# Two slots in each row of sums, one for each pair of columns of a group

## The chip, the cores and the metric

The kernel runs on one core of a Trainium2 chip. The metric is the time of one execution in microseconds (us) on the device, the median of several runs. In the profile the engines are PE (matrix multiply; PEld is its weight load), DVE (vector), ACT (scalar functions), POOL (GpSimd, which here does little but issue gathers and scatters with a list of rows) and SP (which issues the plain transfers). Transfers run on 16 DMA engines that all issuers share; what SP issues goes through the hardware queue q1, what POOL issues through the software queue q0.

## The reference

A graph network of four layers on 100000 nodes with 32 features and 25000 edges. Each layer is `x = x + layer(max(layernorm(x), 0))`:

```
layer 0:  msg = sum of 4 taps of h[dst] by a spline kernel; softmax over the edges of each src; out[src] += share * msg
layer 1:  v = MLP(h[src], h[dst], edge_attr);   out = max over edges with this dst, and h
layer 2:  nei = segment_sum(gate * msg, dst);   curr = h[src of the last edge into this node] @ W
          in_deg = segment_sum(1, dst);         out = relu(where(in_deg > 0, nei + curr, 0))
layer 3:  c = relu(gcn_conv(h));                gcn_conv: segment_sum(h[src] @ W * dinv[src] * dinv[dst], dst) + own term + b
          s = segment_sum((c[src] - c[dst])**2, src);   out = tanh(s / max(count, 1))
```

The edges come sorted by dst. The output is x of all nodes.

## The kernel before

Edges are laid out as 128 partitions by T = 196 columns; partition p holds edges 196p to 196p + 195. A **group** is G = 4 neighbouring columns, 512 edges; there are NG = 49 groups. Within a group the columns 0 and 1 are one **pair**, 2 and 3 the other.

State for nodes lies in tables in HBM: `softmax`, `maxes`, `sums`, `square_sums`. A row of `softmax`, `maxes` or `sums` has two parts of F + 1 = 33 (or 34) floats. In `sums`, part 0 is layer 2's sum of messages with the in-degree in column F, part 1 the sum of the convolution. A row is 2 x 33 floats, 264 B. The tables have NT = 100352 rows.

The stages follow each other, each a block in which all five engines run their own loop over the groups:

- `first_layer` (layer 0).
- `second_layer` (layer 1, the maxima stage): a group's edges read the running maxima of their node (`gather_state`), merge (DVE, `e_new`), and write them back (`scatter_state`), pair by pair, since one pair may hit the rows of the other. POOL's order in `chain` is: gather pair 0, two gathers for a later group, wait `merged`, scatter pair 0, two more gathers, wait for the scatter, gather pair 1, and so on. SP clears 2048 rows of `sums` and of `square_sums` for each group (`clear_rows`), issued after the group's keys as soon as DVE has read the keys before.
- `third_layer` (layer 2, the messages stage): computes messages and adds them to part 0 of `sums`.
- `conv_edges`: reads part 0 of `sums` for src, finishes x, and adds to part 1 of `sums`.
- `square_edges`: reads part 1 for src and the whole row for dst, and adds squared differences to `square_sums`.
- `last_layer`: tanh of the mean over all nodes.

Equal nodes within one column are summed by a matrix product with a 0/1 matrix (`same`, from the keys in DVE's `equal_keys`), and `cross` does the same for the two columns of a pair, so that within a pair only one row of each node is written and the others go to waste rows. Between pairs there is no such merge: adds to one row in flight at the same time could lose one. Therefore `gather_and_add`, used in the last three edge stages, lets POOL wait for `landed` before each pair of adds. Between the pairs of a group it issues half of the gathers for a later group (`ahead`).

In the convolution and squares stages the loops also carry **chunks of nodes** (`AllNodes`, KB = 24 nodes a partition, 3072 nodes): for each node layers 0, 1 and 2 are put together. A chunk takes three turns (stage 0, 1, 2), one behind each edge group: 16 chunks in the convolution, 17 in the squares. SP's queue has, in order of the program: keys of a group, then in stage 1 the load of x and `softmax` for the next chunk; in stage 2 the store of the chunk (it waits for DVE's `done`) and then the loads of `maxes` and `sums` for the next one; then the keys of the next group. A wait in SP's program holds up all that stands behind it.

ACT copies a group's sums from PSUM to `part` (`e_part`, two buffers), and waits before that until the adds that read the buffer have landed.

## Time and profile before

| | us |
|---|---|
| median of 3 runs | 5157.29 |
| lowest, highest | 5155.14, 5162.35 |
| the profiled execution | 5152.53 |
| its span | 5150.8 |
| POOL busy | 3622.7 (70%) |
| DVE busy | 2858.0 (55%) |
| PE, PEld, ACT busy | 1951.3, 1291.6, 1200.9 |

The profile is of one execution. Busy time counts instructions that work; the gap between two of them is idle time, with what ended it named behind an arrow. An arrow to "issue" means that the engine waited for nothing that the profile shows. The stages start near 130, 1330, 2420, 3320, 4068 and 5030 us.

### The profile page before, as it was taken

How to read it: one execution, taken by the hardware profiler on the slowest of the kernel's cores; microseconds unless marked ns; L12 is line 12 of the kernel's file. 1: busy time of each engine (PE TensorE's matmuls, PEld its weight loads, DVE VectorE, ACT ScalarE, POOL GpSimd, SP SyncE). 2: the span in 40 equal slices, each digit the busy share in tenths (PEclk: the TensorE clock that was granted, in tenths of full speed). 3: DMA queues.
4: the chain of work that ended last, by engine and by line, in shares of the span. 5: the costliest groups of instructions: out<-in, count | busy, mean ns of one | idle time of the engine just before them, and what ended most of it. 6: DMA issues, size and time to landing. Idle time of an engine off the chain costs nothing. (4 is left out here: it accounts for less than half of the span.)

```text
span 5150.8 us, 31557 instructions
## 1 busy us (share of the span) xinstructions
PE 1951.3 (38%) x6434; PEld 1291.6 (25%) x6434; DVE 2858.0 (55%) x7972; ACT 1200.9 (23%) x2584; POOL 3622.7 (70%) x3172
## 2 busy tenths in 40 slices
PE   1655555554122122221766656433333223222320
PEld 0222222222111111111433333322232222222220
DVE  4666665664344444443766666565666455555555
ACT  0222222221122222221222222222222122222222
POOL 6566666653677777775777777677777688888874
PEclk8777777776555555555666666655555555555555
DMA  6111111110333332331333333344444343434338
GB/s 253 48 43 49 43 43 49 43 42 25 84 84 85 84 84 74 84 84 47 50 51 48 48 48 48 51 94 94 94 88 86 66 88 71 82 71 88 71 69 315
DMA packets 389501, 395.08 MB, mean 77 GB/s; under 512 B 248521, under 2 KB 281210, under 8 KB 389306
## 3 DMA queue, kind: packets, MB, share of 16 engines
q1 hardware_dynamic: 223098, 322.91, 19.9%
q0 software_dynamic: 166208, 70.15, 13.1%
q14 instruction: 143, 1.17, 0.1%
q8 instruction: 52, 0.85, 0.1%
HBM read 255.97 MB, written 136.83 MB: 76 GB/s over the span
## 5 line engine op out<-in xcount | busy, mean ns | idle before, releaser
L1248 POOL DMA_INDIRECT sums<-e_part,sum_at x392 | 656.3, 1674 | 183.2 <-issue 113.7
L1381 PE MATMUL e_psB<-e_WB,e_hT 128*128 128x512 f32 x392 | 328.6, 935 | 293.3 <-DVE e_prod L1443 293.3
L1223 PE MATMUL e_psV<-e_V,e_same 128*128 128x33 f32 x1176 | 278.7, 349 | 400.0 <-ACT e_part L1930 361.1
L1248 POOL DMA_INDIRECT square_sums<-e_part,square_at x196 | 332.6, 1697 | 77.7 <-issue 57.4
L1223 PEld LDWEIGHTS e_psV<-e_V,e_same 128*128 128x128 f32 x1176 | 251.9, 276 | 464.0 <-issue 339.0
L496 POOL DMA_INDIRECT softmax<-e_new,softmax_at x196 | 194.4, 992 | 213.3 <-DVE e_new L720 161.8
L992 DVE TENSOR_TENSOR e_new<-e_old,kept 128x66 f32<-128x66 f32 x98 | 22.9, 234 | 564.0 <-DMA e_old<-maxes,max_at 563.8
L284 PE MATMUL e_psT<-ident,H 128*128 128x128 f32 x98 | 33.7, 447 | 781.5 <-ACT H L277 781.5
L284 PE MATMUL e_psT<-ident,e_h 128*128 128x128 f32 x294 | 104.7, 422 | 583.8 <-ACT e_h L1768 256.4
L589 PE MATMUL e_psX<-e_WB,e_hT 128*128 128x425 f32 x392 | 283.5, 818 | 88.9 <-DVE e_prod L728 64.1
L491 POOL DMA_INDIRECT e_old<-softmax,softmax_at x196 | 190.0, 969 | 168.3 <-DMA softmax<-e_new,softmax_at 99.3
L890 POOL DMA_INDIRECT maxes<-e_new,max_at x196 | 195.1, 996 | 141.6 <-DVE e_new L992 97.0
L1754 POOL DMA_INDIRECT e_R<-sums,src_half x196 | 211.9, 1081 | 87.0 <-issue 40.5
L1901 POOL DMA_INDIRECT e_CS<-sums,src_half x196 | 218.2, 1113 | 68.8 <-issue 48.5
L255 ACT ACTIVATE e_sq<-e_diff 128x256 f32<-128x256 f32 x147 | 61.2, 416 | 855.2 <-DVE e_diff L250 855.2
L482 POOL DMA_INDIRECT X<-in_x_dram,node_src x196 | 208.2, 1062 | 61.1 <-issue 58.8
L885 POOL DMA_INDIRECT e_old<-maxes,max_at x196 | 191.8, 979 | 79.7 <-issue 62.1
L1340 POOL DMA_INDIRECT e_MX<-maxes,node_src x196 | 191.7, 978 | 71.9 <-issue 46.3
L879 POOL DMA_INDIRECT e_ST<-softmax,node_src x196 | 192.6, 982 | 69.1 <-issue 57.3
L1903 POOL DMA_INDIRECT e_RD<-sums,node_dst x196 | 198.5, 1013 | 59.7 <-issue 48.5
L482 POOL DMA_INDIRECT X<-in_x_dram,node_dst x196 | 193.7, 988 | 59.7 <-issue 59.7
L1340 POOL DMA_INDIRECT e_MX<-maxes,node_dst x196 | 190.3, 971 | 59.7 <-issue 54.9
(300 smaller groups left out, 7000.2 us busy)
## 6 DMA issues: line engine op xcount, KB each, us to landing
H<-softmax SPq DMA_DIRECT2D x33, 816.0 KB, 5.0
softmax<-H SPq DMA_DIRECT2D x1, 26656.0 KB, 74.7
H<-maxes SPq DMA_DIRECT2D x33, 792.0 KB, 5.7
maxes<-zeros SPq DMA_DIRECT2D x49, 528.0 KB, 4.6
sums<-zeros SPq DMA_DIRECT2D x49, 528.0 KB
e_keys<-keyT_src SPq DMA_DIRECT2D x98, 256.0 KB, 3.7
e_keys<-keyT_dst SPq DMA_DIRECT2D x98, 256.0 KB, 3.7
d_S<-square_sums SPq DMA_DIRECT2D x17, 792.0 KB, 8.8
```

The source lines that it names most:

```text
L482: nc.gpsimd.indirect_dma_start(out=M.X[:, side, c, :], out_offset=None, in_=t["x"], in_offset=rows_at(M.node[("src", "dst")[side]], c)).th ...
L496: nc.gpsimd.indirect_dma_start(out=halves(M.softmax), out_offset=rows_at(M.softmax_at, G * g + j), in_=new[j // 2][:, j % 2, :], in_offset ...
L589: nc.tensor.matmul(psX[j % 2][0][:, 0:cut], hT[:, 1, :], w[:, 0:cut], start=True, stop=True)
L879: nc.gpsimd.indirect_dma_start(out=ST[u][:, j, :, :].rearrange("p k w -> p (k w)"), out_offset=None, in_=M.softmax, in_offset=rows_at(M.no ...
L890: nc.gpsimd.indirect_dma_start(out=halves(M.maxes), out_offset=rows_at(M.max_at, G * g + j), in_=new[j // 2][:, j % 2, :], in_offset=None) ...
L1223: last = nc.tensor.matmul(psV[:, j, :], same[:, j, :], V[:, j, 0:width], start=True, stop=not first)
L1248: nc.gpsimd.indirect_dma_start(out=sums, out_offset=rows_at(at, G * g + j), in_=part[g % 2][:, j, :], in_offset=None, compute_op=ALU.add). ...
L1340: return nc.gpsimd.indirect_dma_start(out=MX[u][:, j, :, :].rearrange("p k w -> p (k w)"), out_offset=None, in_=M.maxes, in_offset=rows_at ...
L1381: nc.tensor.matmul(psB[j % 2][:, :, :].rearrange("p f b -> p (f b)"), hT[:, 0, :], WB2[:, j, :, :].rearrange("p f b -> p (f b)"), start=Tr ...
L1754: return nc.gpsimd.indirect_dma_start(out=R[u][:, j, :], out_offset=None, in_=halves(M.sums), in_offset=rows_at(M.src_half[0], G * g + j))
L1901: return nc.gpsimd.indirect_dma_start(out=CS[u][:, j, :], out_offset=None, in_=halves(M.sums), in_offset=rows_at(M.src_half[1], G * g + j))
L1903: return nc.gpsimd.indirect_dma_start(out=RD[u][:, j - G, :, :].rearrange("p k w -> p (k w)"), out_offset=None, in_=M.sums, in_offset=rows ...
```

## The change

Each row of `sums` gets four parts of 33 floats, 528 B: layer 2 in parts 0 and 1, the convolution in parts 2 and 3. Columns 0 and 1 of each group add to the first of the two (`pair_of` = 0), columns 2 and 3 to the second. So the two pairs of a group never add to one place, and in `third_layer` and `conv_edges` (`by_pair` True) the second pair of adds no longer waits for the first. `square_sums` keeps one part, and `square_edges` keeps the wait. `landed` becomes two semaphores, one a pair; the first pair waits for both pairs of the group before. Readers add the two parts: one more DVE operation in an edge group of the convolution (`rel`), two in one of the squares (`RS`, `conv_src`), one in a chunk of nodes. Gathers and loads of these rows bring twice the bytes, and the clear writes twice.

```diff
@@ Memory
-        self.sums = table("sums", [NT, 2 * (F + 1)])
+        self.sums = table("sums", [NT, 4 * (F + 1)])
@@ clear_rows
-        sp.dma_start(tab[bass.ds(P * CR * g, P * CR), :].rearrange("(p r) w -> p (r w)", p=P),
-                     M.zeros[:, 0:CR * tab.shape[1]]).then_inc(cleared, 16)
+        turns = 2 if CR * tab.shape[1] > M.zeros.shape[1] else 1
+        sp.dma_start(tab[bass.ds(P * CR * g, P * CR), :].rearrange("(p a r) w -> p a (r w)", p=P, a=turns),
+                     along(M.zeros[:, 0:CR // turns * tab.shape[1]], turns)).then_inc(cleared, 16)
@@ second_layer, the rows of the sums
+                    s.done(nc.vector.scalar_tensor_tensor(again[:, :], moved[:, :], 4.0, M.pair_of[:, :], ALU.mult, ALU.add))
+                    s.sync()
                     for n in range(2):
-                        s.done(nc.vector.tensor_scalar(M.sum_at[n][:, :], moved[:, :], 2.0, float(n), ALU.mult, ALU.add))
+                        s.done(nc.vector.tensor_scalar(M.sum_at[n][:, :], again[:, :], float(2 * n), None, ALU.add))
@@ gather_and_add
         ahead(0, wanted // 2)
-        wait(pool, landed, 16 * G * g)
-        pool.nop(nofuse=True)
-        pool.wait_ge(part_ready, g + 1)
-        pool.nop(nofuse=True)
-        for j in range(G):
-            if j == 2:
+        for k in range(2):
+            if k:
                 ahead(wanted // 2, wanted)
-                pool.wait_ge(landed, 16 * (G * g + j))
+            for q in range(2):
+                wait(pool, landed[q], 32 * (g + (k > q and not by_pair)))
+            pool.nop(nofuse=True)
+            if k == 0:
+                pool.wait_ge(part_ready, g + 1)
                 pool.nop(nofuse=True)
-            nc.gpsimd.indirect_dma_start(out=sums, out_offset=rows_at(at, G * g + j), in_=part[g % 2][:, j, :],
-                                         in_offset=None, compute_op=ALU.add).then_inc(landed, 16)
+            for j in (2 * k, 2 * k + 1):
+                nc.gpsimd.indirect_dma_start(out=sums, out_offset=rows_at(at, G * g + j), in_=part[g % 2][:, j, :],
+                                             in_offset=None, compute_op=ALU.add).then_inc(landed[k], 16)
@@ AllNodes
-        sp.dma_start(self.R[:, :, 0, :], self.rows(self.M.sums, c)[:, :, 0:F + 1]).then_inc(self.r_in, 16)
+        sp.dma_start(self.R[:, :, :, :].rearrange("p k q w -> p k (q w)"), self.rows(self.M.sums, c)[:, :, 0:2 * (F + 1)]).then_inc(self.r_in, 16)
...
-            s.sync()
             dve.wait_ge(self.r_in, 16 * (c + 1))
+            s.done(nc.vector.tensor_tensor(R[:, :, 0, 0:F], R[:, :, 0, 0:F], R[:, :, 1, 0:F], ALU.add))
+            s.sync()
@@ conv_edges
-                s.done(nc.vector.scalar_tensor_tensor(x, R[u][:, :, 0:F], 0.0, x, ALU.max, ALU.add))
+                wait(dve, droot_ready, g)
+                nc.vector.tensor_tensor(rel[:, :, :], R[u][:, :, 0:W], R[u][:, :, W:2 * W], ALU.add).then_inc(rel_ready, 1)
+                dve.wait_ge(rel_ready, g + 1)
+                s.done(nc.vector.scalar_tensor_tensor(x, rel[:, :, 0:F], 0.0, x, ALU.max, ALU.add))
@@ square_edges
-                s.done(nc.vector.scalar_tensor_tensor(x, RD[u][:, :, 0, 0:F], 0.0, x, ALU.max, ALU.add))
+                wait(dve, droot_ready, g)
+                pairs = RD[u][:, :, :, :].rearrange("p g (k two) w -> p g two k w", two=2)
+                nc.vector.tensor_tensor(RS[:, :, :, :], pairs[:, :, 0, :, :], pairs[:, :, 1, :, :], ALU.add).then_inc(sums_in, 1)
+                s.done(nc.vector.tensor_tensor(conv_src[:, :, :], CS[u][:, :, 0, 0:F], CS[u][:, :, 1, 0:F], ALU.add))
+                dve.wait_ge(sums_in, g + 1)
+                s.done(nc.vector.scalar_tensor_tensor(x, RS[:, :, 0, 0:F], 0.0, x, ALU.max, ALU.add))
```

ACT's square root of the degree (`droot`) reads `rel` or `RS` in place of the gathered rows. The chunk's result `Y` gets a buffer of its own, `nY`.

In the SP queue of `second_layer` one group stands so, before:

```order
L857 DMA e_attr<-in_edge_attr_dram 112x128 [waits e1_attr_free]
L858 DMA e_attr<-in_edge_attr_dram 15x128
L861 DMA e_attr<-in_edge_attr_dram 1x128
L224 DMA e_keys_src<-keyT_src 128x512 [waits e1_keys_free]
L224 DMA e_keys_dst<-keyT_dst 128x512
L219 DMA sums<-zeros 128x1056
L219 DMA square_sums<-zeros 128x528
```

and after the change:

```order
L866 DMA e_attr<-in_edge_attr_dram 112x128 [waits e1_attr_free]
L867 DMA e_attr<-in_edge_attr_dram 15x128
L870 DMA e_attr<-in_edge_attr_dram 1x128
L230 DMA e_keys_src<-keyT_src 128x512 [waits e1_keys_free]
L230 DMA e_keys_dst<-keyT_dst 128x512
L225 DMA sums<-zeros 256x1x1056
L225 DMA square_sums<-zeros 128x528
```

The order is the same; the clear of `sums` has 256 pieces of 1056 floats in place of 128.

On DVE in the convolution stage the end of a chunk (stage 2) and the start of the next edge group stand so, before (a semaphore's name may be that of an earlier stage that used it; `kept` and `H` hold the chunk's buffers):

```order
L1655 TENSOR_TENSOR kept<-H,kept 128x768 [waits e3_n_steps]
L1659 SCALAR_TENSOR_TENSOR kept<-kept 128x768 [waits e3_n_stored,e3_n_r_in,e3_n_steps]
L1813 SCALAR_TENSOR_TENSOR X<-e_R,X 128x128 [waits e3_n_done,e3_x_in0]
L248 TENSOR_REDUCE e_total<-X 128x4 [waits e3_dve_steps]
L250 SCALAR_TENSOR_TENSOR e_diff<-X,e_total 128x128 [waits e3_dve_steps]
```

and after:

```order
L1671 TENSOR_TENSOR kept<-H,kept 128x768 [waits e3_n_steps]
L1673 TENSOR_TENSOR kept<-kept 128x24x32 [waits e3_n_r_in]
L1676 SCALAR_TENSOR_TENSOR e_nY<-kept 128x768 [waits e3_n_steps]
L1834 TENSOR_TENSOR e_rel<-e_R 128x132 [waits e3_n_done,e3_droot_ready,e3_x_in0]
L1836 SCALAR_TENSOR_TENSOR X<-e_rel,X 128x128 [waits e3_rel_ready]
L254 TENSOR_REDUCE e_total<-X 128x4 [waits e3_dve_steps]
L256 SCALAR_TENSOR_TENSOR e_diff<-X,e_total 128x128 [waits e3_dve_steps]
```

Two operations are new: the add of the chunk's two parts (L1673), ahead of the one that lets SP store the chunk, and the add of the group's two parts (L1834).

## Rows read from the trace of the kernel before

**Rows 1.** Windows by stage: length, busy us (instructions) of PE, PEld, DVE, ACT, POOL

```profile
1330.00:2420.00 1090.00, 234.69 (x921) 187.47 (x920) 469.94 (x2357) 234.69 (x385) 748.65 (x763) 0.51 0.29 79
2420.00:3320.00 900.00, 544.67 (x1764) 337.04 (x1764) 581.62 (x1428) 233.45 (x440) 700.99 (x588) 0.65 0.31 48
3320.00:4068.00 748.00, 244.76 (x1023) 203.32 (x1023) 436.72 (x957) 182.60 (x471) 549.22 (x393) 0.53 0.45 87
4068.00:5030.00 962.00, 265.66 (x1041) 224.43 (x1041) 531.63 (x1228) 226.88 (x580) 749.32 (x588) 0.52 0.39 78
```

**Rows 2.** Waits of POOL in the messages stage, 2420 to 3320: us, times, longest

```profile
POOL sums L1248 <- DMA sums<-e_part,sum_at: 9.1, 4, 2.3
```

**Rows 3.** Waits in the convolution stage, 3320 to 4068: us, times, longest

```profile
DVE e_cross L1215 <- DMA e_keys<-keyT_dst: 160.7, 31, 10.1
POOL sums L1248 <- DMA sums<-e_part,sum_at: 54.0, 22, 3.9
POOL e_R L1754 <- DVE e_V L1829: 26.9, 17, 4.2
```

**Rows 4.** Timeline of one cycle of the convolution: start, duration, engine, operation, [idle before]

```profile
3703.78 0.29 DVE L1828 TENSOR_TENSOR H<-e_psR,e_factor 128x128 f32<-128x128 f32 x1 [2.42 <-PE e_psR L1795]
...
3714.71 0.43 DVE L1215 TENSOR_TENSOR e_cross<-e_keys,key_dst 128x256 f32<-128x256 f32 x1 [0.70 <-DMA e_keys<-keyT_dst]
...
3722.82 0.96 DVE L1659 SCALAR_TENSOR_TENSOR kept<-kept 128x768 f32<-128x768 f32 x1
...
3733.28 1.62 POOL L1248 DMA_INDIRECT sums<-e_part,sum_at  x1 [2.24 <-DMA sums<-e_part,sum_at]
3734.52 0.43 DVE L1215 TENSOR_TENSOR e_cross<-e_keys,key_dst 128x256 f32<-128x256 f32 x1 [9.66 <-DMA e_keys<-keyT_dst]
...
3738.48 1.02 POOL L1754 DMA_INDIRECT e_R<-sums,src_half  x1 [1.48 <-DVE e_V L1829]
```

**Rows 5.** Timeline of POOL, the last pair of adds of the convolution

```profile
4062.44 1.54 POOL L1248 DMA_INDIRECT sums<-e_part,sum_at  x1 [2.27 <-DMA sums<-e_part,sum_at]
```

**Rows 6.** Timeline of one group of the maxima stage

```profile
1725.23 0.43 SPq L219 DMA_DIRECT2D sums<-zeros  x1
...
1726.73 0.95 POOL L885 DMA_INDIRECT e_old<-maxes,max_at  x1 [0.30 <-issue]
...
1727.98 1.04 POOL L885 DMA_INDIRECT e_old<-maxes,max_at  x1 [0.30 <-issue]
...
1732.75 0.23 DVE L992 TENSOR_TENSOR e_new<-e_old,kept 128x66 f32<-128x66 f32 x1 [3.64 <-DMA e_old<-maxes,max_at]
...
1733.77 0.99 POOL L890 DMA_INDIRECT maxes<-e_new,max_at  x1 [2.23 <-DVE e_new L992]
...
1740.96 0.95 POOL L885 DMA_INDIRECT e_old<-maxes,max_at  x1 [0.30 <-issue]
...
1743.51 0.23 DVE L992 TENSOR_TENSOR e_new<-e_old,kept 128x66 f32<-128x66 f32 x1 [9.17 <-DMA e_old<-maxes,max_at]
```

**Rows 7.** Waits of POOL over the whole span: us, times, longest

```profile
POOL maxes L890 <- DVE e_new L992: 97.0, 52, 2.6
```

**Rows 8.** DMA queues from 1728.5 to 1729.7: packets, MB, share of 16 engines

```profile
q1 hardware_dynamic: 161, 0.50, 103.2%
```

**Rows 9.** DMA queues from 3729.75 to 3731.25, within a load of sums

```profile
q1 hardware_dynamic: 1790, 0.24, 112.4%
q0 software_dynamic: 182, 0.02, 26.9%
```

**Rows 10.** The page's groups of instructions: count, busy us, mean ns, idle before

```profile
L1903 POOL DMA_INDIRECT e_RD<-sums,node_dst x196 | 198.5, 1013 | 59.7 <-issue 48.5
```

**Rows 11.** Timeline of one group of the squares stage

```profile
4517.66 0.28 ACT L1930 ACTIVATE e_part<-e_psV 128x132 f32<-128x132 f32 x1 [7.67 <-DMA square_sums<-e_part,square_at]
...
4537.35 0.26 ACT L1930 ACTIVATE e_part<-e_psV 128x132 f32<-128x132 f32 x1
...
4540.46 1.62 POOL L1248 DMA_INDIRECT square_sums<-e_part,square_at  x1 [0.30 <-issue]
```

More of the change, by code:

```diff
@@ L113, in halves, with slots @@
 def halves(table):
-    return table.rearrange("n (k w) -> (n k) w", k=2)
+    return slots(table, 2)
+def slots(table, k):
+    return table.rearrange("n (k w) -> (n k) w", k=k)
 class Semaphores:
@@ L1226, in sum_equal, with gather_and_add @@
     return last
-def gather_and_add(nc, pool, wanted, gather_one, sums, at, part, sems, depth):
+def gather_and_add(nc, pool, wanted, gather_one, sums, at, part, sems, depth, by_pair):
     x_in, x_used, part_ready, landed = sems
@@ L1264, in gather_and_add @@
             ahead(0, wanted)
-    pool.wait_ge(landed, 16 * G * NG)
+    for k in range(2):
+        pool.wait_ge(landed[k], 32 * NG)
 def third_layer(nc, t, M):
@@ L1305, in third_layer @@
         psV = ps("psV", [P, G, W])
-        landed, part_ready = sem("landed", True), sem("part_ready")
+        landed, part_ready = [sem(f"landed{k}", True) for k in range(2)], sem("part_ready")
         x_in = [sem(f"x_in{u}", True) for u in range(2)]
@@ L1342, in gather_one @@
                     in_offset=rows_at(M.node[("src", "dst")[side]], c))
-            gather_and_add(nc, pool, 2 * G, gather_one, halves(M.sums), M.sum_at[0], part,
-                           (x_in, norm.centred, part_ready, landed), 2)
+            gather_and_add(nc, pool, 2 * G, gather_one, slots(M.sums, 4), M.sum_at[0], part,
+                           (x_in, norm.centred, part_ready, landed), 2, True)
         @block.scalar
@@ L1350, in copy_out @@
                 act.wait_ge(sums_ready, g + 1)
-                wait(act, landed, 16 * G * (g - 1))
+                for k in range(2):
+                    wait(act, landed[k], 32 * (g - 1))
                 nc.scalar.activation(part[v][:, :, :], psV[:, :, :], ACT.Copy).then_inc(part_ready, 1)
@@ L1529, in __init__ @@
         self.X = borrow(0, KB, F)
[L1530 removed]
+        self.R = borrow(1, KB, 2, F + 1)
         self.acc = [borrow(1, KB, F) for k in range(2)]
[L1532 removed]
+        self.diff, self.sq, self.h = (borrow(1, KB, F) for k in range(3))
+        self.Y = sb("nY", [P, KB, F])
         self.hT = borrow(1, KB // G, P)
@@ L1715, in conv_edges @@
         D = 3
-        R = [sb(f"R{u}", [P, G, W]) for u in range(D)]
+        R = [sb(f"R{u}", [P, G, 2 * W]) for u in range(D)]
+        rel = sb("rel", [P, G, W])
         droot = sb("droot", [P, G])
@@ L1727, in conv_edges @@
         psV = ps("psV", [P, G, W])
-        landed, part_ready = sem("landed", True), sem("part_ready")
+        landed, part_ready = [sem(f"landed{k}", True) for k in range(2)], sem("part_ready")
         x_in = [sem(f"x_in{u}", True) for u in range(D)]
@@ L1755, in gather_one @@
                                                     in_offset=rows_at(M.src_half[0], G * g + j))
-            gather_and_add(nc, pool, G, gather_one, halves(M.sums), M.sum_at[1], part,
-                           (x_in, V_ready, part_ready, landed), D)
+            gather_and_add(nc, pool, G, gather_one, slots(M.sums, 4), M.sum_at[1], part,
+                           (x_in, V_ready, part_ready, landed), D, True)
         @block.scalar
@@ L1777, in body @@
                     act.wait_ge(sums_ready, g)
-                    wait(act, landed, 16 * G * (g - 2))
+                    for k in range(2):
+                        wait(act, landed[k], 32 * (g - 2))
                     copy_out(act, g - 1)
@@ L1855, in square_edges @@
         D = 3
-        CS = [sb(f"CS{u}", [P, G, W]) for u in range(D)]
-        RD = [sb(f"RD{u}", [P, G, 2, W]) for u in range(D)]
+        CS = [sb(f"CS{u}", [P, G, 2, W]) for u in range(D)]
+        conv_src = sb("conv_src", [P, G, F])
+        RS = sb("RS", [P, G, 2, W])
+        RD = [sb(f"RD{u}", [P, G, 4, W]) for u in range(D)]
         droot = sb("droot", [P, G])
@@ L1872, in square_edges @@
         psV = ps("psV", [P, G, W])
-        landed, part_ready = sem("landed", True), sem("part_ready")
+        landed, part_ready = [sem(f"landed{k}", True) for k in range(2)], sem("part_ready")
         x_in = [sem(f"x_in{u}", True) for u in range(D)]
@@ L1928, in body @@
                     act.wait_ge(sums_ready, g)
-                    wait(act, landed, 16 * G * (g - 2))
+                    for k in range(2):
+                        wait(act, landed[k], 32 * (g - 2))
                     nc.scalar.activation(part_of(part, g - 1), psV[:, :, :], ACT.Copy).then_inc(part_ready, 1)
@@ L1981, in edges @@
                 s.sync()
-                s.done(nc.vector.tensor_tensor(both[:, G:2 * G, :], RD[u][:, :, 1, 0:F], hD[:, :, :], ALU.add))
+                s.done(nc.vector.tensor_tensor(both[:, G:2 * G, :], RS[:, :, 1, 0:F], hD[:, :, :], ALU.add))
                 s.sync()
```

24 lines of the change are left out of this document (14 added, 10 removed).

## The prediction

> **What bounds the kernel now.** I read the table by stage first, then who waited for whom, then the timeline of one group or one cycle in each stage. The stage table [rows 1] cuts the span at the borders of the stages: the first layer (before 1330 us, not touched), the stage of the running maxima (second_layer, 1090 us, 49 groups, 22.2 us a group), the stage of the messages (third_layer, 900 us), the convolution (748 us), the squares (962 us). POOL issues every gather and scatter, and an instruction is followed by 0.30 us in which it issues nothing; 588 instructions in the messages stage are 701 us busy and 176 us of such gaps, together 877 of 900 us: POOL is the bound there. The same sum for the squares is 749 + 176 = 925 of 962 us: POOL again. In the convolution it is 549 + 118 = 667 of 748 us, so something else sets the pace there, and for the maxima it is 749 + 229 = 978 of 1090 us.
>
> The change removes one of two waits of POOL in every group, so I ask next what that wait costs. In the messages stage it is 9.1 us in all, 4 times in 49 groups [rows 2]: four gathers stand between the pairs, and the first pair has landed meanwhile. In the convolution it is 54.0 us, 22 times [rows 3]. But in that stage DVE waits 160.7 us for keys, and POOL waits 26.9 us for DVE's e_V.
>
> One cycle of the convolution, three groups, shows who leads [rows 4]. DVE finishes a chunk of nodes (the op at 3722.82), SP then issues the store, the loads of maxima and sums and, behind them, the keys, and DVE stands 9.66 us until these keys land, at 3734.52. POOL meanwhile waits 2.24 us for the first pair to land, and then, at 3738.48, 1.48 us for e_V. POOL has caught up with DVE after every key wait, with or without the pair wait. What sets the end of the cycle is the chain DVE, SP, transfers, DVE.
>
> **The change, part by part.** *The pair wait of the convolution.* Taken away, the second pair starts 2 us earlier, and POOL waits those 2 us more at the next gather, for e_V. I price it at 0 for the 15 or so that sit in the cycles. Behind the last gather of a stage nothing stands between the pairs, and there POOL is alone: each second pair waits 2.3 us [rows 5], now only once a group. The messages stage has three such groups, the convolution four. The last of them is a sure gain of 2 us each; the others depend on when ACT has the next part. I take 4 and 6 us, 10 us together (bounds 4 and 16).
>
> *The larger clear in the maxima stage.* Rows of sums are 528 B instead of 264 B, so each of 49 clears writes 1056 KB instead of 528 KB. It is issued by SP at 1725.23, and POOL's two gathers of maxima start at 1726.73 and 1727.98 [rows 6]. The second is in DVE's hands at 1732.75, 4.8 us after its start; the gather of the other pair, with no clear near it, takes from 1740.96 to 1743.51, 2.55 us. POOL sits 2.23 us idle for it, and over the stage 97.0 us [rows 7], about 2 us a group. So the late landing is on the path already. Why it is late: between 1728.5 and 1729.7 the 16 engines moved hardware-queue packets alone, 161 of them, 0.50 MB in 1.2 us, busy 103% [rows 8]; not one packet of POOL's queue is in that window, though the gather of 1726.73 had been issued. The gather is served when the clears are through. Another 540,672 B at 417 GB/s are 1.3 us, all of it in front of a gather that POOL has nothing to cover with: 48 x 1.3 = 62 us. Bounds: 0 (the gather slips in between) and, since the landing is already 2.2 us late for some 800 KB of clears, 1.5 us a group, 72 us.
>
> The Trainium skill (DMA: Bandwidth & Descriptors, Queues, rings and completion order) says that each DMA engine takes turns between its queues, one packet of some 9 to 17 descriptors at a time. By that rule the gather would be let in before the clear is through and lose less than 1.3 us; the window just named speaks against it, though one packet of eight descriptors an engine would look the same.
>
> *The chunk loads.* The load of sums now brings 264 B of each row instead of 132 B, in the same 3072 pieces, ahead of the keys in one queue. In the middle of such a load 1790 packets, 0.24 MB, went in 1.5 us [rows 9], so the load takes 2.6 us, 13.4 ns a packet and engine. Twice the bytes cost between 0 (count decides) and 2.6 us (bytes decide). A packet of [rows 8] has 3.1 KB and takes 16 x 1.2 / 161 = 119 ns; a straight line between the two gives 4.7 ns for 132 B more, by 192 packets an engine 0.9 us. I take 0.9, as both ends of that line are measured. In the convolution it delays the keys, 15 x 0.9 = 13.5 us. By the Trainium skill's account of small descriptors (DMA: Bandwidth & Descriptors, Why small descriptors are slow), 32 B a cycle and 3 cycles on top, the step would be from 8 to 12 cycles, that is 1.3 us, and the sum 6 us larger.
>
> *The add of the two slots of a chunk.* One more DVE operation of 128 x 768 before the operation at 3722.82, which lasts 0.96 us [rows 4]; it stands between the last add and the store that SP waits for, so it is on the chain: 16 x 0.97 = 15.5 us in the convolution.
>
> *The add of the two slots of an edge group* (128 x 132, some 0.3 us, then ACT's root waits for it). Of three groups in a cycle one does it ahead of the 9.66 us key wait; one ahead of a key wait of 0.70 us at 3714.71; in the third DVE stands 2.42 us for PE at 3703.78, which is busy with the nodes' matmuls [rows 4]. All three hide it: 0 (at most 48 x 0.3 = 15 us, if none did).
>
> *The squares.* The waits of its adds stay as they were; its gathers bring rows of twice the length with the same number of instructions, and POOL's time for one doesn't follow the row length (e_RD, rows of 264 B, 1013 ns in the mean [rows 10]; e_R, rows of 132 B, 1.02 us [rows 4]). DVE gets 0.4 + 0.3 us a group and 0.97 a chunk, and the keys come 0.9 later. What covers it: POOL is the bound, and in the group with the key wait the part is ready at 4537.35 + 0.26 while POOL takes it at 4540.46 - 0.30, a margin of 2.55 us [rows 11]. The edge adds stand ahead of the key wait and vanish in it; 0.97 + 0.9 = 1.9 us are on the chain from 4517.66, under 2.55. Price 0. With the load at its upper bound it would be 3.6 - 2.55 = 1 us, by 16 cycles 17 us.
>
> *Small ones.* One more operation for the row numbers at the end of the maxima stage, 0.4 us; a table of pair numbers made by POOL at the start, beside the loads, 0; two more waits of POOL a group that are already met, 0.
>
> **Sum.** 62 + 0.4 + 13.5 + 15.5 - 10 = 81 us. The profiled execution took 5152.5 us (its span 5150.8), the median is 5157.3 and lies within 0.1% of it; with 81 us the first becomes 5234, the median 5238.
>
> **Rivals.**
> *Taking turns.* If POOL's queue is let in while the clear is under way, the clear costs at most half of its 1.3 us a group, in the middle 0.3, 15 us in all instead of 62: 5191. For it: 182 packets of POOL's queue pass within the load of sums in [rows 9]. Against it: [rows 8].
> *Bytes decide.* The load of sums costs 2.6 us: 15 x 1.7 = 26 us more in the convolution and 17 us in the squares, 5281. For it: the load moves at 0.24 MB in 1.5 us, 160 GB/s, far under the 417 of the clears, so bytes might be dear there. Against: the straight line.
> *POOL sets the pace of the convolution.* Then the 54 us of waits are gained, with 9 us of the messages stage, and what I charge to DVE there is covered: -63 us. It decides if DVE's next group can start earlier because an add has landed earlier. With my price of the clear that gives 5157, no change; it is a gain as soon as the clear costs under about 1.1 us a group, and at 0 it gives 5094. For it: 54 us are real idle time of POOL. Against: 26.9 us of waits for e_V in the same stage, one in each cycle, and DVE's 160.7.
> *The change doesn't do what it says.* Only half can go: the first pair still waits for both pairs of the group before. In the messages stage the removed wait is met anyway. This is in my sum already.
>
> **How the numbers follow.** Forecast 5238, its own range 5215 to 5262, chance 0.55; turns 0.15; bytes 0.18; POOL sets the pace 0.09, half of it no change and half a gain; 0.03 for worse than all. The range 5180 to 5290 takes in the first three and leaves out the last two and some edges. A measurement of this kernel can tell about 0.2%, 10 us, from no change; faster 0.05, same 0.05, slower 0.90.
>
> **What would show it.** The maxima stage some 62 us longer, with the wait for e_new near 3.4 us a group and the second gather landing after 6 us. The convolution 20 to 25 us longer, waits for landed adds inside the cycles gone, waits for e_V near 3.7 us, the key wait near 10.5 us. The messages stage shorter by 4 us at its end alone. The squares the same, POOL without waits for e_part. The prediction is wrong if the second gather of maxima lands as early as before, if the convolution gets shorter, or if POOL waits for parts in the squares.

## The result, and the profile after

| | us |
|---|---|
| before, median of 4 runs | 5159.82 (5155.14 to 5167.03) |
| after, median of 4 runs | 5219.54 (5212.53 to 5224.85) |
| ratio after / before | 1.0116, 95% interval 1.0104 to 1.0129 |
| span of the profiled execution | 5217.9, before 5150.8 |

The change made the kernel 60 us slower; in the profiled executions it is 67 us. 5238 had been forecast.

Windows of the kernel after, cut where POOL issues the first gather of a stage (maxima, messages, convolution, squares; columns as in [rows 1]):

```profile
1305.17:2472.09 1166.92, 236.96 (x932) 189.18 (x932) 475.66 (x2376) 237.72 (x391) 768.78 (x784) 0.52 0.33 99
2472.09:3369.36 897.27, 536.45 (x1764) 331.99 (x1764) 581.84 (x1429) 233.90 (x441) 700.33 (x589) 0.66 0.30 48
3369.36:4125.72 756.36, 251.52 (x1023) 209.50 (x1023) 464.96 (x1022) 183.62 (x471) 544.57 (x393) 0.52 0.46 99
4125.72:5087.10 961.38, 265.76 (x1041) 224.22 (x1041) 572.49 (x1341) 227.02 (x579) 763.02 (x588) 0.51 0.44 95
```

Cut in the same way (so a little other than in [rows 1]), the kernel before has 1123.3, 900.1, 748.9 and 946.1 us. All stage lengths below are of this cut:

| us | maxima | messages | convolution | squares |
|---|---|---|---|---|
| forecast of the difference | +62.4 | -4 | +23 | 0 |
| difference in the traces | +43.6 | -2.8 | +7.5 | +15.2 |

The start (2.2 us) and the last layer (1.4 us) make up the other 3.6 us. The total was met better than its terms: three were too large, and one that had been set to nothing was 15 us. Each stage length is that of one profiled execution. Stages whose code no edit touches differ between the kernels of this study by up to 6 us (the squares take 946.1 us before, 951.6 in `late_clear_before`), so a few us of a stage are not told from nothing.

**Maxima.** The timeline of one group after, as [rows 6]:

```profile
1721.25 0.52 SPq L225 DMA_DIRECT2D sums<-zeros  x1
...
1723.99 1.05 POOL L894 DMA_INDIRECT e_old<-maxes,max_at  x1 [0.30 <-issue]
...
1729.67 0.23 DVE L1001 TENSOR_TENSOR e_new<-e_old,kept 128x66 f32<-128x66 f32 x1 [4.54 <-DMA e_old<-maxes,max_at]
...
1730.69 0.99 POOL L899 DMA_INDIRECT maxes<-e_new,max_at  x1 [3.14 <-DVE e_new L1001]
```

The clear stands as far ahead of the gathers as before. From the second gather's start to its use are 5.68 us (4.77 before), and POOL waits 3.14 instead of 2.23 us: 0.91 us in this group. In the mean of the 49 groups the time from this gather to its use is 5.08 us, before 4.20. Over the span POOL's waits for e_new grew from 97.0 to 137.7 us:

```profile
POOL maxes L899 <- DVE e_new L1001: 137.7, 51, 3.1
```

These 40.7 us are nearly all of the stage's 43.6. The DMA queues from 1724.0 to 1727.0, packets, MB and share of 16 engines:

```profile
q1 hardware_dynamic: 381, 1.23, 101.3%
q0 software_dynamic: 17, 0.01, 1.1%
```

For three microseconds the engines carry SP's transfers, the clears above all, and 17 packets of POOL's queue get in.

**Convolution.** Waits from 3363 to 4120, as [rows 3]:

```profile
DVE e_cross L1226 <- DMA e_keys<-keyT_dst: 149.7, 31, 10.1
POOL e_R L1773 <- DVE e_V L1852: 76.9, 17, 6.5
```

No wait for landed adds is left (54.0 before), and the wait for e_V has grown from 26.9 to 76.9 us: 50 of the 54 us came back in the next wait.

One cycle, as [rows 4]:

```profile
3730.63 0.95 DVE L1673 TENSOR_TENSOR kept<-kept 128x768 f32<-128x768 f32 x1
...
3731.61 0.96 DVE L1676 SCALAR_TENSOR_TENSOR e_nY<-kept 128x768 f32<-128x768 f32 x1
...
3733.55 0.58 SPq L1584 DMA_DIRECT2D kept<-sums  x1
...
3742.67 0.42 DVE L1226 TENSOR_TENSOR e_cross<-e_keys,key_dst 128x256 f32<-128x256 f32 x1 [8.62 <-DMA e_keys<-keyT_dst]
...
3746.62 1.02 POOL L1773 DMA_INDIRECT e_R<-sums,src_half  x1 [5.27 <-DVE e_V L1852]
```

The chunk add is there, and the keys still end the cycle. From the last operation of a chunk to that of the next, the mean of the 15 cycles is 45.16 us, before 44.29. Together the cycles are 13.0 us longer. Behind the last gather the stage takes 56.3 us, before 62.3: that is where the removed wait pays. The key wait shown is not 10.5 us, as forecast, but 8.62 (9.66 before).

**Squares.** POOL had 749.3 us of its own instructions in this stage and has 763.0 now, in the same 588; its gaps have hardly grown (196.8 us before, 198.4 after). The group of the page whose mean grew most, after:

```profile
L1927 POOL DMA_INDIRECT e_CS<-sums,src_half x196 | 227.5, 1161 | 69.0 <-issue 59.1
```

It was 1113 ns before. The mean of e_RD, whose rows have doubled as well, stayed at 1016 ns (1013 before, [rows 10]). The gathers e_R of the convolution, whose rows doubled too, went from 1081 to 1065 ns. So the row length is not what lengthens it. The timeline of POOL and of the chunk's operations on DVE in the kernel after:

```profile
4517.34 0.96 DVE L1671 TENSOR_TENSOR kept<-H,kept 128x768 f32<-128x768 f32 x1
4517.44 1.68 POOL L1927 DMA_INDIRECT e_CS<-sums,src_half  x1 [0.30 <-issue]
4518.22 0.95 DVE L1673 TENSOR_TENSOR kept<-kept 128x768 f32<-128x768 f32 x1
4519.21 0.96 DVE L1676 SCALAR_TENSOR_TENSOR e_nY<-kept 128x768 f32<-128x768 f32 x1
4519.42 2.23 POOL L1261 DMA_INDIRECT square_sums<-e_part,square_at  x1 [0.30 <-issue]
```

and the same place before:

```profile
4520.49 0.96 DVE L1655 TENSOR_TENSOR kept<-H,kept 128x768 f32<-128x768 f32 x1
4520.59 1.68 POOL L1901 DMA_INDIRECT e_CS<-sums,src_half  x1 [0.30 <-issue]
4521.49 0.96 DVE L1659 SCALAR_TENSOR_TENSOR kept<-kept 128x768 f32<-128x768 f32 x1
4522.57 1.62 POOL L1248 DMA_INDIRECT square_sums<-e_part,square_at  x1 [0.30 <-issue]
```

The gather of 1.68 us starts 0.10 us after L1671 (before: L1655), and it was as long before the change. What is new is the scatter. Before, it starts behind the end of the last operation and takes 1.62 us; after, with one operation more in the row, it starts 0.21 us into L1676 and takes 2.23. That happens in 13 of the 17 chunks; before, no scatter of this stage starts within L1659.

Counted over the whole stage, a lengthened gather (over 1.1 us) or scatter (over 1.7 us) always starts while a TENSOR_TENSOR or SCALAR_TENSOR_TENSOR operation of DVE is running: 74 gathers and 37 scatters before, 82 and 46 after, without an exception. Those that start at another time take 0.94 to 1.03 us (gathers) and 1.54 to 1.64 us (scatters). A DVE operation as long, but with one input, lengthens nothing:

```profile
4597.51 0.95 DVE L1633 TENSOR_REDUCE e_n_ssq<-kept 128x24 f32<-128x768 f32 x1
4597.72 1.62 POOL L1261 DMA_INDIRECT square_sums<-e_part,square_at  x1 [0.30 <-issue]
```

### The profile page after: what moved, and what is told of

It reads as the page before. It is cut to its first block and busy times, and to the rows that moved or that the text cites. A ratio compares the mean times of both kernels' runs of the same rounds, so it can differ in the third digit from the quotient of the medians.

```text
span 5217.9 us, 31836 instructions
## 1 busy us (share of the span) xinstructions
PE 1946.3 (37%) x6434; PEld 1289.3 (25%) x6434; DVE 2930.2 (56%) x8153; ACT 1203.5 (23%) x2584; POOL 3630.2 (70%) x3173
## 5 line engine op out<-in xcount | busy, mean ns | idle before, releaser
L899 POOL DMA_INDIRECT maxes<-e_new,max_at x196 | 195.2, 996 | 185.4 <-DVE e_new L1001 137.7
L1773 POOL DMA_INDIRECT e_R<-sums,src_half x196 | 208.8, 1065 | 138.5 <-DVE e_V L1852 76.9
L1929 POOL DMA_INDIRECT e_RD<-sums,node_dst x196 | 199.1, 1016 | 59.7 <-issue 51.8
```

Source lines behind the costliest of these rows:

```text
L899: nc.gpsimd.indirect_dma_start(out=halves(M.maxes), out_offset=rows_at(M.max_at, G * g + j), in_=new[j // 2][:, j % 2, :], in_offset=None) ...
L1773: return nc.gpsimd.indirect_dma_start(out=R[u][:, j, :], out_offset=None, in_=halves(M.sums), in_offset=rows_at(M.src_half[0], G * g + j))
L1929: return nc.gpsimd.indirect_dma_start(out=RD[u][:, j - G, :, :].rearrange("p k w -> p (k w)"), out_offset=None, in_=M.sums, in_offset=rows ...
```

## The experiments

Theory: the loss is three prices of the second slot (larger clear, chunk add, larger chunk load), and the removed wait is worth only what stands behind the last gathers. Rivals: POOL sets the pace of the convolution, and the wait is worth its 54 us; or the longer rows of the gathers cost as such. Ratios are against the kernel before, which was measured anew beside each batch of runs (medians 5154.46, 5149.95 and 5148.23 us). So kernels of different batches are compared by their ratios and by the stages of their traces, not by their times. The diffs are shortened.

**The wait put back** (`keep_wait`).

```diff
-                           (x_in, V_ready, part_ready, landed), D, True)
+                           (x_in, V_ready, part_ready, landed), D, False)
```

and the same in the messages stage: the second pair of adds waits for the first again.

> The changed kernel with the wait between the two pairs of adds put back in the messages stage and the convolution; the two slots, the larger clear, loads and gathers stay. Theory A (in the cycles of the convolution the chain DVE, SP, keys sets the pace, so the wait costs only behind the last gathers): messages stage +3 us, convolution +7 us, all of it behind the last gather; POOL's waits for e_V fall back from 77 to about 27 us and its waits for landed adds rise to about 54 us; the cycle stays at 45.2 us; in all 10 us over the changed kernel, ratio to the kernel before 1.013 to 1.014. Rival B (taking the wait away also moved POOL's transfers out of the way of the keys, which is why the convolution grew by 7 and not by 23 us): cycle 46 us, convolution +20 us, ratio 1.016 or more.

Measured: 5230.58 us, 1.0142 (1.0125 to 1.0158), against 1.0116 with the change whole, so some 13 us more. In the trace the messages stage is 4.9 and the convolution 6.8 us longer than after; the cycle has 45.23 us against 45.16. The waits of POOL in its convolution, 3372 to 4125:

```profile
POOL sums L1261 <- DMA sums<-e_part,sum_at: 47.6, 19, 3.5
POOL e_R L1773 <- DVE e_V L1852: 39.6, 15, 6.0
```

The two sum to 87 us, where the kernel after has 76.9 in the second alone. Inside the cycles the wait is worth next to nothing (1.0 us over 15 cycles). Behind the last gather of the convolution it is worth 5.7 us, behind that of the messages 4.1; with all else the two stages differ by 11.7 us.

**The chunk add left out** (`no_chunk_add`).

```diff
-            s.done(nc.vector.tensor_tensor(R[:, :, 0, 0:F], R[:, :, 0, 0:F], R[:, :, 1, 0:F], ALU.add))
```

> The changed kernel without the DVE add of the two slots in a chunk of nodes (the chunk then lacks the second slot of layer 2's sum); it still loads both. Theory A (the add is on the chain of the convolution; in the squares it holds POOL's gather instructions up, which got 13 us longer): convolution -15 us, squares -10 us, mean of e_CS back from 1161 to near 1115 ns. Rival B (the squares' 15 us come from the keys, 0.9 us later a cycle): convolution -15 us, squares 0, e_CS unchanged.

Measured: 5209.09 us, 1.0108 (1.0091 to 1.0125). The medians don't tell it apart from the kernel after (1.0116); what follows rests on the trace, of an execution that was the fastest of its four. Convolution 6.6 us, where 15 had been expected, squares 10.4 us shorter than after, as expected. Its squares window:

```profile
4118.04:5069.01 950.97, 265.16 (x1041) 223.77 (x1041) 557.52 (x1324) 227.41 (x579) 752.38 (x588) 0.52 0.44 96
```

POOL's instructions are back from 763.0 to 752.4 us, and that is the whole of the stage's gain. Other traces bear it out: with the chunk add POOL's instructions in the squares take 760.2 to 768.6 us and the stage 958.7 to 966.2 (six kernels of this study), without it 749.3 to 756.8 and 946.1 to 952.5 (eight). The expectation named the wrong instructions, though. The mean of e_CS is 1150 ns, not 1115; it is the scatters that come back, by 8.2 us (in the kernel after, then here):

```profile
L1261 POOL DMA_INDIRECT square_sums<-e_part,square_at x196 | 336.4, 1716 | 79.2 <-issue 67.5
L1261 POOL DMA_INDIRECT square_sums<-e_part,square_at x196 | 328.2, 1674 | 79.5 <-issue 64.2
```

That is about 13 scatters at 2.23 instead of 1.62 us, 7.9 us. In the convolution the add was not worth 16 x 0.97 us: without it the time from the chunk's store to the use of the keys is 10.95 us (mean of the first 15 chunks), with it 10.31, so 0.6 of each 0.97 comes back as a longer key wait.

**Half of the chunk load** (`half_load`): SP loads the first slot of the chunk's sums alone.

> The changed kernel with the chunk's load of sums cut back to the first slot (132 B of each row; the DVE add stays and adds stale values, so layer 2's sum in the chunks is wrong). Theory A (as above; the load costs 0.9 us of the keys' time, seen in the squares where the time from the store to the keys grew from 9.7 to 10.5 us, but POOL is the bound there): squares 0, the time from the store to the keys back to 9.7 us; convolution -10 us, since its chain has no cover. Rival B (the squares' 15 us come from the later keys): squares -15 us.

Measured: 5206.84 us, 1.01 (1.0084 to 1.0117). Convolution 6.1 us shorter than after (10 expected), 0.4 us a cycle (10.31 to 9.90 from store to keys); squares 2.7 us shorter, within what equal stages differ by, and far from the 15 of the rival. The load itself lands 7.5 us after its issue (median in the convolution) instead of 8.4, but only 0.4 of these 0.9 us reach the use of the keys. Before the change it was 8.2 us, so not all of the 0.9 is what the change added.

**The larger clear alone** (`double_clear_before`): the kernel before, with another 528 KB cleared for each group in a table that nobody reads (the lines that make the table are left out here).

```diff
-                clear_rows(sp, M, (M.sums, M.square_sums), g, cleared)
+                clear_rows(sp, M, (M.sums, M.unused, M.square_sums), g, cleared)
```

> The kernel before with a further clear of 528 KB a group, to a table that nothing reads, put behind the clear of sums in the maxima stage; nothing else is changed. Theory A (a gather of POOL's is served only when SP's clears are through; the changed kernel lost 44 us in this stage): maxima stage +40 to +62 us, e_new waits for e_old longer by the same, all other stages unchanged, ratio 1.008 to 1.012. Rival B (the engines take turns, and the 44 us came from something else in the change): within 10 us of the kernel before.

Measured: 5200.66 us, 1.0089 (1.0072 to 1.0106). The maxima stage is 41.8 us longer, the other stages within 2 us. The gather behind the clear is used 5.07 us after its start, as in the kernel after (5.08). The clear's bytes are 42 of the 43.6 us of that stage.

**A late clear** (`late_clear`, on the kernel after).

```diff
                 sp.wait_ge(keys_free, g + 1)
                 sp.nop(nofuse=True)
                 for k in ("src", "dst"):
                     spread_keys(sp, M, k, keys[k], u, g, keys_in[k])
+                wait(sp, merged, 2 * g - 4)
+                sp.nop(nofuse=True)
                 clear_rows(sp, M, (M.sums, M.square_sums), g, cleared)
```

> The changed kernel with SP waiting, before the clears of a group, until DVE has merged the second pair of the group that is under way, so that the clears no longer stand ahead of a gather that DVE waits for. Theory A (each second gather of maxima lands behind the clears): its landing falls from 5.7 to about 3 us, POOL's wait for e_new nearly goes; the clears now meet the scatter behind it, which has 2 us of room; maxima stage -100 to -150 us. Rival B (the gather is late for the keys' sake or its own): maxima stage within 15 us of the changed kernel.

Measured: 5155.41 us, 1.001 (1.0 to 1.0019). The maxima stage is 1107.9 us, 59 less than after, where 100 to 150 had been expected. POOL's waits in the maxima stage (1330 to 2420):

```profile
POOL e_old L896 <- DMA maxes<-e_new,max_at: 56.5, 42, 2.7
POOL maxes L901 <- DVE e_new L1003: 15.7, 6, 3.1
```

The gather is now used 2.62 us after its start, and the wait for e_new has fallen from 137.7 to 15.7 us. But the clear now lies in front of POOL's scatter, and the gather behind that waits for it to land: 56.5 us, 9.9 before the edit. POOL's own instructions in the stage also take 9 us more (777.9 against 768.8).

**The late clear on the kernel before** (`late_clear_before`, the same edit).

> The kernel before with the late clear alone: SP issues the clears of a group of the maxima stage only after DVE has merged the pair two pairs back. With two slots the same edit took the maxima stage from 1166.9 to 1107.9 us, 15 us below that of the kernel before. If the late landing of the second gather is made by clears in flight, as in my theory, half the bytes end at the same floor: maxima stage 1105 to 1108 us and nothing elsewhere, so 15 to 18 us faster than the kernel before, ratio 0.997. If the floor depends on the bytes cleared, the stage goes to about 1085 us, 38 us faster in all, ratio 0.993. If the edit only helped because the larger clear was so large, the time is that of the kernel before.

Measured: 5097.24 us, 0.9897 (0.988 to 0.9913). The maxima stage is 1070.2 us, 53 less than before; the expectation of 15 to 18 missed, and so did the 38 of the other reading. Its waits:

```profile
POOL maxes L892 <- DVE e_new L994: 18.2, 7, 3.1
POOL e_old L887 <- DMA maxes<-e_new,max_at: 14.1, 8, 2.0
```

With half of the bytes the clear fits between the gathers and the landing of the scatter; with all of them it does not. The wait for the scatter differs by 42 us (56.5 and 14.1), about what lies between the two maxima stages (1107.9 and 1070.2).

**Keys earlier in SP's queue** (`early_keys`, on the kernel after: the keys of a group two groups ahead, in front of the chunk's store and loads, in the convolution and the squares).

```diff
+            for g in range(NG):
+                if g == 0:
+                    keys_of(0)
+                    keys_of(1)
+                keys_of(g + 2)
+                nodes.sync(sp, g // 3, g % 3)
```

> The changed kernel with each group's keys put into SP's queue two groups earlier in the convolution and the squares, so that they stand ahead of the store and loads of a chunk and no longer behind them; nothing else is changed. Theory A (the chain DVE, SP, keys sets the pace of the convolution, 45.1 us a cycle, and POOL needs 45.1 - 4.3 = 40.8 us): DVE's wait for keys goes from 150 us to near 0, the cycle to 41 us, the convolution -65 us; the squares are POOL's, 0 to -3 us. Rival B (POOL or the nodes' work set the pace anyway): convolution within 10 us of the changed kernel.

Measured: 5180.92 us, 1.0061 (1.0044 to 1.0078). The convolution falls from 756.4 to 720.0 us, the squares stay (962.7). What DVE waits for then, 3372 to 4122:

```profile
DVE e_n_dens L1625 <- ACT e_n_fade L1689: 72.5, 14, 5.7
DVE H L1856 <- PE e_psR L1820: 68.5, 49, 2.7
```

No key wait is left. Behind it stood ACT's part of the chunk, so 36 us came and not the 65 that had been expected. That the squares did not move, with 1.80 us from store to keys in place of 10.51, says that their 15 us were not on the chain of the keys.

**Early keys on the kernel before** (`early_keys_before`).

> The same move of the keys in the kernel before, with its pair waits. Theory A: DVE's key wait goes, POOL is then the bound with its pair waits inside the cycle, 44.3 - 1.6 = 42.7 us; convolution -25 us; the pair wait, worth nothing before, would now be worth about 2 us a cycle, 35 us with what is gained behind the last gather. Rival B (the pair wait costs nothing with early keys either): the same cycle as the changed kernel with early keys.

Measured: 5127.22 us, 0.9956 (0.9939 to 0.9972). Convolution 26 us shorter than before, 722.8 us, where the same edit with two slots gives 720.0. So the 35 us that the pair wait was to be worth once the keys come early did not come; the rival with the same cycle holds (42.0 us a cycle, with two slots 42.3).

**Both edits** with two slots (`both`) and with one (`both_before`).

> The changed kernel with both moves, early keys and late clears. The two are in different stages, so the gains should add up: with theory A for both about 5219 - 65 - 120 = 5035 us, faster than both kernels; if both rivals hold, 5219 us.

> The kernel before (one slot) with the late clear and the early keys, beside the changed kernel with the same two edits, 5121.9 us. This tells whether two slots are worth anything once both chains are out of the way. By my reading: the maxima stage equal (1107), the messages stage 3 us longer and the convolution 3 us longer than with two slots (no pair wait behind the last gathers), the squares 10 to 14 us shorter (no chunk add and no longer load beside POOL's instructions): 5 to 8 us faster than with two slots, some 5115 us, ratio to the kernel before 0.993. If POOL sets the pace of the convolution as soon as the keys come early, the removed pair wait is worth up to 50 us there and two slots win: this kernel then stays at 5127 - 15 = 5112 only if that gain is absent, and two slots at 5122 would have to show it; the traces by stage decide.

Measured: 5121.88 us, 0.9945 (0.9928 to 0.9961), and 5078.21 us, 0.986 (0.9843 to 0.9876). Windows of the four stages with two slots, then with one:

```profile
1301.81:2410.44 1108.63, 236.95 (x932) 189.28 (x932) 477.35 (x2376) 237.83 (x391) 777.94 (x784) 0.52 0.35 105
2410.44:3305.55 895.11, 540.47 (x1764) 334.57 (x1764) 582.00 (x1429) 234.02 (x441) 700.26 (x588) 0.66 0.29 48
3305.55:4025.71 720.16, 260.19 (x1023) 219.12 (x1023) 465.06 (x1022) 186.92 (x471) 553.25 (x392) 0.52 0.48 104
4025.71:4991.95 966.24, 265.00 (x1041) 224.29 (x1041) 570.32 (x1341) 227.53 (x579) 768.60 (x588) 0.52 0.42 95
```

```profile
1302.80:2372.47 1069.67, 234.88 (x932) 187.47 (x932) 476.68 (x2375) 237.71 (x391) 778.95 (x785) 0.52 0.30 84
2372.47:3271.00 898.53, 536.20 (x1764) 332.50 (x1764) 582.01 (x1429) 234.11 (x441) 700.13 (x589) 0.66 0.29 48
3271.00:3996.98 725.98, 260.57 (x1023) 219.61 (x1023) 438.08 (x957) 185.25 (x471) 550.17 (x393) 0.52 0.45 90
3996.98:4946.60 949.62, 266.02 (x1041) 224.91 (x1041) 529.61 (x1226) 227.42 (x579) 754.06 (x588) 0.51 0.38 79
```

Both expectations missed. For two slots it had added up gains of 65 and 120 us to 5035; in the traces the edits gave 36 us in the convolution and 58 in the maxima. For one slot it had the maxima stage at 1107 us instead of 1070, and so 5115.

With both waits out of the way two slots win 3.4 us in the messages stage and 5.8 in the convolution, and pay 39.0 in the maxima and 16.6 in the squares. The 5.8 us lie behind the last chunk: from its store to the end of the convolution are 40.0 us with two slots and 48.8 with one, while the 15 cycles together take 634.4 and 633.2 us. One slot with the two edits is the fastest kernel of this study, 1.4% below the kernel before.

**A DVE add more in the squares** (`extra_add_before`, and `extra_copy_before` with a copy in its place), in the kernel before, 49 times.

```diff
             def edges(g, u, i):
+                s.done(nc.vector.tensor_tensor(spare[2][:, :], spare[0][:, :], spare[1][:, :], ALU.add))
+                s.sync()
                 dve.wait_ge(x_in[u], 16 * 2 * G * (i + 1))
```

> The kernel before, and in the squares stage DVE does one add of 128x768 floats more at the start of each of the 49 edge groups, into a buffer that nobody reads or waits for (nothing of the computation changes). It tells why the squares grew by 15 us. Theory A, a long DVE operation holds up POOL's gather and scatter instructions that run beside it: the 16 chunk adds were worth 10.4 us, 0.65 us each, so 49 of them make POOL's busy time and the stage 25 to 35 us longer, with gathers of 1.6 us in place of 1.0 beside them. Theory B, the 15 us were the chain store, load, keys, DVE: this add stands ahead of waits with slack, so POOL's busy time stays at 749 us and the stage within 5 us.

> As the one with an extra add in the squares stage, but the operation is a copy of the same 128x768 floats (one operand read in place of two), 49 times. If any DVE operation of this size holds POOL up for its whole length, the stage grows by the copy's duration share: with a copy of half the add's length about 15 us. If only operations with two operands in memory do it, 0 us. If the length of POOL's stall is fixed for each collision, the same 25 to 35 us as the add.

Measured: 5150.8 us, 1.0008 (0.9998 to 1.0017), and 5146.86 us, 0.9997 (0.9988 to 1.0007). POOL's own time in the squares is 752.6 and 754.8 us, against 749.3 before; but kernels whose squares have the code of before show 749.3 to 755.0 (`late_clear_before`) themselves, so neither moved it beyond that. The 25 to 35 us of theory A did not come. The copy takes some 0.6 us, and its 15 us did not come either. Where the add lies:

```profile
4511.89 1.62 POOL L1248 DMA_INDIRECT square_sums<-e_part,square_at  x1 [0.30 <-issue]
4511.91 0.97 DVE L1962 TENSOR_TENSOR e_spare<-e_spare 128x768 f32<-128x768 f32 x1
...
4546.97 0.96 DVE L1640 SCALAR_TENSOR_TENSOR kept<-kept,e_n_total 128x768 f32<-128x768 f32 x1
4547.11 1.64 POOL L1902 DMA_INDIRECT e_CS<-sums,src_half  x1 [0.30 <-DMA square_sums<-e_part,square_at]
4547.85 0.95 DVE L1962 TENSOR_TENSOR e_spare<-e_spare 128x768 f32<-128x768 f32 x1
```

25 of the 49 lie beside a scatter alone, which keeps its 1.62 us; and in all 25 the scatter had started first, by 0.01 to 0.66 us, as here by 0.02. The lengthened gathers beside an added operation, as the second here, started ahead of it too, and (all but the first, at the start of the stage) within L1640: it is that operation that lengthened them, not the add. Only six instructions of POOL start while an added operation runs at all; four of them are lengthened, by some 0.2 us each, and those started some 0.6 us into it. So theory A's mechanism stands, and its sum was wrong: it charged each operation, where only one that POOL's instruction starts behind costs anything. In this place hardly any did. The copy, which has one input, could have told less: two instructions start while it runs, and neither is longer.

Theory B, the chain, fell with `early_keys`. What is shown is that the chunk add costs the squares 10.4 us in the trace and that this sits in POOL's own instructions.

## Why the prediction was right, and where it was wrong

*What bounds each stage.* Shown for the convolution: the removed wait came back as e_V (`keep_wait`), and the keys' chain led (`early_keys`). Not even with the keys early did POOL set the pace by this wait: the 5.8 us between `both` and `both_before` lie behind the last chunk. That the convolution would grow by 20 to 25 us did not come true, it grew by 7.5.

*The clear, 62 us.* The mechanism held (`double_clear_before`), the size was off: 42 to 44 us, 0.9 us a group. The step that failed is "all of it in front of a gather": of the 1.3 us of traffic that was worked out, 0.9 arrive at the gather. Why 0.4 do not, no run separates.
The 17 packets above are few but not none. The "taking turns" rival, whose price was 0.3 us a group, is further off than my 1.3. The Trainium skill's rule of turns between queues (DMA: Bandwidth & Descriptors, Queues, rings and completion order) hands over after a whole packet of some 9 to 17 descriptors. The profile's packets are smaller: the 381 have 3.2 KB each in the mean, about one piece of a clear (4.2 KB) or of the keys (2 KB). They are 24 for an engine, by an estimate from the skill's 9 to 17 one to three turns, so 17 against 381 neither shows the rule nor refutes it. That the gather would lose less than 1.3 us, as the prediction worked out by it, agrees with the 0.9.

*The chunk load, 13.5 us.* 6.1 measured in the convolution, 0.4 us a chunk, so the term was mis-sized by half: the load with half the bytes lands 0.9 us earlier, but the keys behind it are used only 0.4 us earlier. How far stages of the same code differ (some 4 us) is left as the uncertainty of the 6.1. The 1.3 us by cycles are further off, and "bytes decide" (26 us more) is out.

*The chunk add, 15.5 us in the convolution.* 6.6, again by some 4 us. The step "so it is on the chain: 16 x 0.97" failed: the key wait behind it shrank by 0.6 us a cycle. Which part of SP's queue or of the transfers takes it up was not tried.

*The edge adds, 0 us.* After the measured terms (6.1 + 6.6 - 6.8 = 5.9) the convolution's 7.5 leave 1.6 us for them and for all else. Convolutions of the same code differ by 4 us between kernels here (748.9 before, 744.8 in `extra_add_before`), so 0 is not told from 1 or 2 us; the bound of 15 us is refuted.

*The pair wait.* Near 0 in the cycles, as forecast. The tails: 4 and 6 us forecast; behind the last gather 4.1 and 5.7 by `keep_wait`, over the whole stages 4.9 and 6.8. The last adds of the convolution after, where [rows 5] had a wait for the first pair between them:

```profile
4109.10 1.54 POOL L1261 DMA_INDIRECT sums<-e_part,sum_at  x1 [2.44 <-issue]
4110.94 1.54 POOL L1261 DMA_INDIRECT sums<-e_part,sum_at  x1 [0.30 <-issue]
4112.79 1.54 POOL L1261 DMA_INDIRECT sums<-e_part,sum_at  x1 [0.30 <-issue]
4114.64 1.54 POOL L1261 DMA_INDIRECT sums<-e_part,sum_at  x1 [0.30 <-issue]
```

*The squares, 0 us.* The step that failed is "Price 0". I had asked whether DVE's added work reaches the chain that POOL waits for, found a margin of 2.55 us, and POOL indeed waits no longer than before: 961.4 - 763.0 = 198.4 us without an instruction, before 946.1 - 749.3 = 196.8. What I had not asked is whether DVE's work lengthens POOL's instructions in a stage that these fill. It did, by 13.7 us, and 10.6 of these were gone without the chunk add. The other 3.1 us and the 1.6 us of gaps are within what equal stages differ by. A trace of it was to be seen before the change: e_CS had 1113 ns in the mean, with rows half as long as those of e_RD, which had 1013 [rows 10], and 74 gathers and 37 scatters of the stage were lengthened.
The Trainium skill (SBUF — State Buffer, SBUF: two separate sides) says that an operation of DVE with two inputs in that memory and an instruction of POOL that reads it exclude each other: the one that starts first keeps the shared port for its whole length, and the other waits. For POOL the traces agree. The gather that starts 0.10 us into the 0.96 us of L1671 takes 1.68 us instead of 0.94 to 1.03, and the 25 scatters that had started ahead of the extra add keep their 1.62. For DVE they do not: these 25 adds take 0.95 to 0.98 us, though a scatter of 1.62 us had started before each.

*Small ones.* The start, priced at 0, was 2.2 us longer in the trace, in `late_clear_before` 1.5 us shorter: not told apart.

*The errors cancelled in part.* Too much for the clear (18 us), the load (7) and the add (9), and nothing for the squares (15): in sum 81 against 67 in the traces and 60 in the medians. Without the 15 us of the squares the time would have been some 5204 us, under 5215, the lower end of the forecast's own range. That the total lies so near is in this part luck.

## What to carry to other kernels

Before a wait is paid away with more bytes and more operations, ask which wait comes next on the same engine: 50 of the 54 us of this one came back at the next gather. Bulk clears want to be issued where no gather or scatter that somebody waits for is about to land; moving 49 of them cost one wait of SP and gave 1%. In a stage that one engine's instructions fill, look at the spread of their durations, not only at its waits, and at what was already running on DVE when the long ones started: in this kernel a DVE operation with two inputs costs POOL something when POOL's instruction starts behind it, and hardly anything when POOL was first.

## What was not expected of the hardware

- In the squares POOL's gather instruction took 0.94 to 1.03 us, and 1.68 when it started 0.1 us into a two-input DVE operation of 128x768 floats (0.96 us); a scatter took 2.23 instead of 1.62 when it started 0.21 us into one. A one-input operation as long (0.95 us) changed neither, nor did a two-input one that started after POOL's instruction.
- A plain transfer that SP issues right behind a load of 3072 pieces is held up in the issue itself. SP's queue in the convolution after:

```profile
3733.55 0.58 SPq L1584 DMA_DIRECT2D kept<-sums  x1
3734.23 5.26 SPq L230 DMA_DIRECT2D e_keys<-keyT_dst  x2
```

  The last row holds two issues, of two groups; the first takes 4.79 us, the other 0.38. At 3716.05, behind the loads of x and `softmax`, the keys' issue takes 0.38 us. So a part of the key wait lies in issuing them behind the load of 3072 pieces. In `early_keys` such an issue still takes 5.53 us, but DVE has no key wait left.
- The same 528 KB more of clearing a group cost 42 us in the traces in front of a gather (`double_clear_before`) and 39 us in front of a scatter (`both` against `both_before`, maxima stage).
